# A GNN update pass: the native fp32 product replaced by three products of rounded parts, the low part of the rows formed on GpSimd

**Profile.** How to read it: one execution, slowest core, us unless ns; L and a number is a source line. 1 busy time by engine, 2 the same in 40 slices (tenths; PEclk the granted TensorE clock), 3 DMA queues, 4 the chain that set the end, 5 groups by cost and what they waited for, 6 DMA issues and landing times. The chain is left out here.

```text
span 3774.7 us, 63568 instructions
## 1 busy us (share of the span) xinstructions
PE 3489.8 (92%) x20633; PEld 3310.1 (88%) x20633; DVE 2446.4 (65%) x4808; ACT 1466.1 (39%) x1995; POOL 1127.2 (30%) x1591
## 2 busy tenths in 40 slices
PE   7998999999999799179996999996999998999999
PEld 6998999999999455059996999996999997899999
DVE  4878888248534599348885777775444443677777
ACT  3333344222222355036664444443333333344443
POOL 6550211324522200448882122122212211222121
PEclk9999999999999899589998999998999999999999
DMA  4878999767864598236663333343333343455554
GB/s 114 279 257 281 276 300 299 243 205 253 254 208 157 186 307 283 90 116 221 220 218 131 127 123 129 129 137 123 121 126 126 129 140 133 139 182 186 183 182 145
DMA packets 358061, 703.72 MB, mean 186 GB/s; under 512 B 84581, under 2 KB 177474, under 8 KB 357930
## 3 DMA queue, kind: packets, MB, share of 16 engines
q1 hardware_dynamic: 243194, 472.36, 39.8%
q10 hardware_dynamic: 70160, 155.79, 10.8%
q0 software_dynamic: 44576, 73.90, 6.7%
HBM read 428.96 MB, written 376.82 MB: 213 GB/s over the span
## 5 line engine op out<-in xcount | busy, mean ns | idle before, releaser
L749 DVE TENSOR_TENSOR fr_lo<-fr_ins,fr_hi 128x768 fp32r<-128x768 f32 x158 | 151.7, 960 | 193.3 <-ACT fr_hi L1184 189.7
L1326 PE MATMUL fr_prod<-fr_w_hi,fr_hi 128*128 128x396 f32 x948 | 258.1, 353 | 8.8 <-DVE fr_lo L749 8.4
L2490 DVE SCALAR_TENSOR_TENSOR c3a_y<-c3a_prod,dinv,next_const 128x768 f32<-128x768 f32 x79 | 80.4, 1018 | 284.5 <-PE c3a_prod L2663 284.5
L1326 PE MATMUL fr_prod<-fr_wu_hi,fr_hi 128*128 128x396 f32 x948 | 254.0, 349 | 0.0
L2663 PE MATMUL c3a_prod<-next_w_hi,c3a_hi 128*128 128x384 f32 x948 | 249.4, 345 | 1.9 <-DVE c3a_lo L2480 1.9
L2663 PE MATMUL cv_prod<-next_w_hi,cv_hi 128*128 128x384 f32 x948 | 249.4, 344 | 1.9 <-DVE cv_lo L2480 1.9
L2663 PE MATMUL c3b_prod<-next_w_hi,c3b_hi 128*128 128x384 f32 x948 | 249.3, 344 | 1.9 <-DVE c3b_lo L2480 1.9
L1326 PE MATMUL fr_prod<-fr_w_lo,fr_hi 128*128 128x396 f32 x948 | 250.2, 345 | 0.0
L1326 PE MATMUL fr_prod<-fr_w_hi,fr_lo 128*128 128x396 f32 x948 | 250.0, 345 | 0.0
L1326 PE MATMUL fr_prod<-fr_wu_lo,fr_hi 128*128 128x396 f32 x948 | 248.8, 343 | 0.0
L1326 PE MATMUL fr_prod<-fr_wu_hi,fr_lo 128*128 128x396 f32 x948 | 248.2, 343 | 0.0
(11 more groups left out here) (607 smaller groups left out, 9021.2 us busy)
## 6 DMA issues: line engine op xcount, KB each, us to landing
x<-fr_zrow SPq DMA_DIRECT2D x156, 384.0 KB
x<-up_x_o ACTq DMA_DIRECT2D x78, 396.5 KB, 4.0
h<-fr_outs SPq DMA_DIRECT2D x78, 396.0 KB, 4.0
u<-fr_outs SPq DMA_DIRECT2D x78, 396.0 KB, 2.8
up_ut<-u SPq DMA_DIRECT2D x78, 396.0 KB, 4.9
agg<-fr_zrow SPq DMA_DIRECT2D x78, 390.0 KB
turned_x<-fr_ins SPq DMA_DIRECT2D x79, 384.0 KB, 4.1
fr_ins<-turned_x SPq DMA_DIRECT2D x79, 384.0 KB, 4.9
```

What stands on the lines that cost most here:

```text
L749: v.tensor_tensor(lo[:, s2, :, :], whole, hi[:, s2, :, :].bitcast(F32), ALU.subtract).then_inc(split_done, 1)
L1326: made = nc.tensor.matmul(prods[s2][:, bank, 0:c1 - c0], l[:, s2, s, :], w[:, s, c0:c1], start=(s == 0 and i == 0), stop=(s == KC - 1 and ...
L2490: v.scalar_tensor_tensor(y3, p3, g["dinv"][:, bass.ds(t, 1)], c3, ALU.mult, ALU.add).then_inc(prod_read, 1)
```

**Starting point.**

| What | Value |
| --- | --- |
| Time, median of 3 runs | 3774.42 us (3772.77 to 3775.84) |
| The profiled execution: its own time | 3776.43 us |
| The profiled execution: span | 3774.7 us |
| Granted TensorE clock, mean of the span | 0.962 |
| First and last product of the update pass start at | 1265.1 and 1502.6 us |
| TensorE busy, whole span | 3489.8 us (92%) |
| VectorE busy, whole span | 2446.4 us (65%) |
| ScalarE busy, whole span | 1466.1 us (39%) |
| GpSimd busy, whole span | 1127.2 us (30%) |

**Task.**

```python
out1 = gat_conv(x_norm, src, dst, W1, a_src1, a_dst1, b1, H1, C1, N)
out2 = gat_conv(out1, src, dst, W2, a_src2, a_dst2, b2, H2, C2, N)   # (10000, 192)
combined = jnp.concatenate([x, out2], axis=-1)
return combined @ Wu + bu                                             # (10000, 768)
...
x = _layernorm(x + _L0_gnn_ref(...), axis=-1)
```

**Modification.** The weights are rounded once by ScalarE to `w_hi`, and VectorE forms `w_lo`, the rest. For each tile ScalarE reads the transposed rows twice, once rounded to `ot_hi` and once in full to `ot`; GpSimd subtracts the two into `ot_lo`. TensorE then multiplies `hi·hi + hi·lo + lo·hi`, three products in the place of one.

```diff
+        ot_hi, ot_lo = sb("ot_hi", [P, 2, 2, P], F32R), sb("ot_lo", [P, 2, 2, P], F32R)
+        w_hi, w_lo = sb("w_hi", [P, 2, CU], F32R), sb("w_lo", [P, 2, CU], F32R)
...
-            over_tiles(pool, means)
+            def low(t, slot, turn):
+                pool.wait_ge(ot_rounded, t + 1)
+                pool.wait_ge(copied, t + 1)
+                s2 = slot % 2
+                nc.gpsimd.tensor_tensor(ot_lo[:, s2, :, :], ot[:, s2, :, :], ot_hi[:, s2, :, :].bitcast(F32), ALU.subtract).then_inc(ot_split, 1)
+
+            def step(t, slot, turn):
+                means(t, slot, turn)
+                b = back(t, slot, turn, 2)
+                if at_least(t, 2) and live(b[0]):
+                    low(*b)
+            over_tiles(pool, step, 2)
...
+            for half in range(2):
+                dve.wait_ge(w_rounded, half + 1)
+                cols = slice(half * HALFC, (half + 1) * HALFC)
+                v.tensor_tensor(w_lo[:, :, cols], g["w_up"][:, :, cols], w_hi[:, :, cols].bitcast(F32), ALU.subtract).then_inc(w_split, 1)
...
+            for half in range(2):
+                cols = slice(half * HALFC, (half + 1) * HALFC)
+                nc.scalar.activation(w_hi[:, :, cols], g["w_up"][:, :, cols], ACT.Copy).then_inc(w_rounded, 1)
...
-                nc.scalar.activation(ot[:, slot % 2, :, :].rearrange("p k c -> p (k c)"), turned_ps[:, slot % 2, 0:2 * P],
+                nc.scalar.activation(ot_hi[:, s2, :, :].rearrange("p k c -> p (k c)"), turned_ps[:, s2, 0:2 * P], ACT.Copy).then_inc(ot_rounded, 1)
+                nc.scalar.activation(ot[:, s2, :, :].rearrange("p k c -> p (k c)"), turned_ps[:, s2, 0:2 * P],
                                      ACT.Copy).then_inc(copied, 1)
...
-                pe.wait_ge(copied, t + 1)
+                pe.wait_ge(ot_rounded, t + 1)
+                pe.wait_ge(ot_split, t + 1)
...
                 for half in range(2):
+                    cols = slice(half * HALFC, (half + 1) * HALFC)
                     for k in range(2):
-                        made = nc.tensor.matmul(prods[s2][:, half, 0:HALFC], ot[:, s2, k, :], g["w_up"][:, k, half * HALFC:(half + 1) * HALFC],
-                                                start=(k == 0), stop=(k == 1))
+                        for i, (l, w) in enumerate(((ot_hi, w_hi), (ot_hi, w_lo), (ot_lo, w_hi))):
+                            made = nc.tensor.matmul(prods[s2][:, half, 0:HALFC], l[:, s2, k, :], w[:, k, cols],
+                                                    start=k == 0 and i == 0, stop=k == 1 and i == 2)
                 made.then_inc(multiplied, 1)
...
+                if not at_least(t, 2):
+                    pe.wait_ge(w_split, 2)
```

More of the change, by code:

```diff
@@ L1511, in update_pass @@
         w_zero, w_in, mean_put = sem("w_zero"), sem("w_in"), sem("mean_put")
+        w_rounded, w_split, ot_rounded, ot_split = sem("w_rounded"), sem("w_split"), sem("ot_rounded"), sem("ot_split")
         padded, turned, copied, multiplied, prod_read = sem("padded"), sem("turned"), sem("copied"), sem("multiplied"), sem("prod_read")
```

**Effect.** New time over old: 1.0074, so slower.

The changed kernel takes 3804.75 us (median of four times, 3800.73, 3801.21 and twice 3808.29) against 3774.82 us before (median of four): ratio 1.0074, 95% interval 1.0061 to 1.0088, 30 us slower. The profiled execution, of 3808.29 us (span 3806.6), is the slowest of them; that of the kernel before took 3776.43 us (span 3774.7).

What follows compares the result with a forecast made beforehand. The prediction took TensorE as the update pass's apparent bound with VectorE right beside, so relief would gain at most 3 us. The longer chain to each product would nearly cancel that: 3776 us, range 3768 to 3792.

Steps and rivals of the forecast that it cites:

- the cheaper product would not show: Update pass: TensorE alone would give back 0.65 us a tile, 50 us over 79 tiles, but VectorE stands right beside.
- The 0.04 us a tile that the prediction still allowed: Update pass: the most that could be gained, 2.95 us a tile against 2.99, 3 us in all.
- VectorE's work for four tiles and a turn of the loop: Update pass: four additions 2.85 us apart plus about 0.4 us at the loop's turn, 11.8 us or 2.95 a tile.
- TensorE's work for a tile: Update pass after the change: twelve products and two transposes, some 164 ns each, about 2.3 us against 2.99.
- The price of the subtraction: GpSimd's new subtraction on the way to each product, a third as wide as one of 2.02 us: 0.65 us.
- the first tile would start about 1 us later: Start of the update pass: the longer chain to the product delays the first tile by about 1 us.
- the longer ring over two reads, GpSimd and TensorE: Addition to the addition three tiles on, close to three periods; where it binds, a few hundredths of a us per tile.
- gain and loss nearly cancel: The sum for the update pass: at most 3 us gained against the longer chain's cost, giving 3776 us.
- the strongest way to the slower side: GpSimd's subtraction is dearer, or slows VectorE beside it, by 0.2 us a tile: 16 us, 3790 us.

**Why the prediction was wrong.**

The main cause of the measured 30 us: VectorE's shift (minus mean times scale, one column), which reads two SBUF tensors, does not proceed while GpSimd's subtraction of two SBUF tensors runs. It went from 161 to 462 ns, 23.7 us over 79 tiles, and in 72 of the 75 tiles in which the two overlap it ends within 0.03 us of the subtraction's end. In a kernel of 3800.4 us, in which TensorE already didn't wait for the subtraction, taking the subtraction away brought the time to 3770.5 us; both leave out the low part's share of the product. With VectorE's instructions behind the reciprocal given operands or results in PSUM or only one SBUF tensor, and the subtraction kept, it took 3778.5 us.

The Trainium skill, "SBUF — State Buffer", section "Who interferes with whom", states that a VectorE instruction with two SBUF inputs contends with a GpSimd instruction that reads SBUF, and that the port pair which the two share is an exclusive lock. The trace agrees: in one tile of the loop the shift took 0.39 us in the place of 0.16, up to the end of a subtraction of 0.72 us. The same section of the Trainium skill states that `tensor_scalar` can enter a two-port mode and can then contend as well. The score part, a `tensor_scalar` over 24 columns from SBUF to SBUF, fits that with 0.38 us in the place of 0.23 us once the shift was freed, but no run here shows the mode in which it ran.

Step by step:

- That the cheaper product would not show, as VectorE's own work fills the period, was right. With twelve products and no subtraction TensorE was busy for 159 of 180 us, against 179, and the time was the same (3770.5 against 3772.4 us, interval of the ratio 0.9984 to 1.0004). The additions were 3.01 us apart, against 3.00 before.
- Two sizes on the way to that were off, without effect on the outcome. The 0.04 us a tile that the prediction still allowed did not come: it put VectorE's work for four tiles and a turn of the loop at 11.8 us, and the trace has 12.0 us before (additions at 1299.58 and 1311.62) and 12.1 us with the twelve products and no subtraction (1297.55 and 1309.70). TensorE's work for a tile, put at 2.3 us, came out at some 2.6 us (78.0 us for 417 records, fourteen a tile).
- The price of the subtraction, estimated at 0.65 us, measured 0.72 us: near enough.
- That the first tile would start about 1 us later was right: from the pass's first load to its first addition 25.0 us before (1244.56 to 1269.58) and 26.2 us after (1254.56 to 1280.78).
- That the longer ring over two reads, GpSimd and TensorE might bind was not borne out: with TensorE off that chain the kernel still took 3800.4 us, and with the whole chain in place but VectorE's instructions freed it took 3778.5 us. TensorE's idle 0.7 us a tile ahead of the products is slack.
- The step that failed is the sum, "gain and loss nearly cancel". It priced the subtraction only as GpSimd's time on the way to the product and put nothing in for VectorE being slowed beside it. That VectorE might be slowed stood only as the strongest way to the slower side, at 0.2 us a tile and 3790 us. The possibility was named there, without the instruction that it would meet; it belonged in the sum, at 0.30 us a tile. On the engine that sets the period such a hold is paid in full: the shift grew by 0.30 us a tile and the period by 0.34.

Not all of the 30 us is in that hold. From the first to the last addition the pass grew by 26.5 us (233.8 to 260.3), of which the shift is 23.7. Of the other 2.8 us, 1.4 are idle time of VectorE ahead of its additions (8.8 us against 7.4, without the wait ahead of the first one) and 0.5 is one score part of 0.71 us; the rest was not traced. The profiled execution began the pass 10 us later than the one before (1244.56 against 1254.56), in code that the change does not touch, and gave 5.8 us back behind the pass. The profiled executions of the five other variants, with the same code ahead of the pass, began it at 1238.5 to 1246.2 us, so the late start is no effect of the change. Such shifts are as large as the spread of the changed kernel's runs (3800.73 to 3808.29), and no run here explains them.

**What to carry to other kernels.**

Before work goes to an idle GpSimd, look at what VectorE executes at that moment: where VectorE sets the period, a VectorE instruction that takes two tensors from SBUF can be lengthened by most of the GpSimd instruction, and so can one like the score part here, a `tensor_scalar` over 24 columns from SBUF to SBUF. Beside a subtraction of 0.72 us the longest shift took 0.65 us in the place of 0.16. Such a hold stands in the profile as busy time, not as idle time, so compare the mean duration of each unchanged instruction before and after, and the instructions started per stretch. An engine that is 99% busy need not be the only bound: where a neighbour fills the same period, relieving it buys nothing, as here with 20 of 180 us freed on TensorE and the time unchanged.

**What the runs showed of the hardware.**

- The hold passes on: with the shift freed, the next instruction in order was held in its place, 0.38 us against 0.23. Of the 30 us of loss, freeing the shift alone gave back 11 us (3791.1 us, as a `tensor_scalar`) or 13 us (3789.0 us, with its second operand in PSUM), freeing the score part as well 22 us (3778.5 us).
- Not every `tensor_scalar` from SBUF to SBUF was held: the shift, of one column, ran beside the subtraction in 0.21 us, as long as in the tiles without one (212 to 215 ns over all 79), while the score part, of 24 columns, was held. The two differ in width and in the number of operations, and no run separates these. With the result in PSUM the 24 columns took 0.24 us.
- A reciprocal of one column and the shift with one operand in PSUM ran beside the subtraction unhindered (0.12 and 0.16 us on average).
